# One block diagonal for both score products of a decoder layer, and a new placement of the front of each chunk

**Profile.** How to read it: one execution, slowest core, us unless ns; L and a number is a source line. 1 busy time by engine, 2 the same in 40 slices (tenths; PEclk the granted TensorE clock), 3 DMA queues, 4 the chain that set the end, 5 groups by cost and what they waited for, 6 DMA issues and landing times.

```text
span 664.3 us, 12034 instructions
## 1 busy us (share of the span) xinstructions
PE 506.6 (76%) x3232; PEld 344.8 (52%) x3232; DVE 353.6 (53%) x1077; ACT 317.1 (48%) x721; POOL 339.8 (51%) x426
## 2 busy tenths in 40 slices
PE   4526667777687887877877787887999999989940
PEld 3314335444353454444534352776778788777740
DVE  7314627567568486575574844355434444434426
ACT  5413536536555455364452233453555665555620
POOL 7210424538648376274472646465765556565530
PEclk9757859869689598696795665697999999999985
DMA  3252653845728527456155211111222431111119
GB/s 90 50 76 62 125 98 85 159 94 123 167 67 185 101 77 161 71 114 136 50 121 83 65 56 39 53 45 37 62 65 65 124 98 43 48 43 40 35 61 325
DMA packets 56272, 59.78 MB, mean 90 GB/s; under 512 B 8921, under 2 KB 37748, under 8 KB 56209
## 3 DMA queue, kind: packets, MB, share of 16 engines
q1 hardware_dynamic: 51888, 50.55, 34.1%
q0 software_dynamic: 4320, 8.47, 4.2%
HBM read 20.04 MB, written 13.71 MB: 51 GB/s over the span
## 4 chain that ended last, share of the span: by engine, by line
PE 50%; DVE 13%; DMA 12%; issue 11%; SPq 6%; POOL 4%; ACT 4%; POOLq 0%; DVEq 0%; ACTq 0%
DMA Qst<-ql 8%; PE pO L1430 6%; PE pT L1419 5%; PE pS L1408 5%; PE pO L1435 4%; PE pT L1324 4%; PE pA L1235 4%; PE pS L1302 4%; SPq L366 4%; PE pO L1338 3%; DVE mx L918 2%; PE pS L1409 2%; PE pS L1410 2%; PE pS L1411 2%; PE pA L1247 2%
## 5 line engine op out<-in xcount | busy, mean ns | idle before, releaser
L520 POOL TENSOR_SCALAR_AFFINE_SELECT PT<-PT 128x512 f32<-128x512 f32 x128 | 82.2, 642 | 165.7 <-ACT PT L744 165.2
L918 DVE TENSOR_REDUCE mx<-pS 128x4 f32<-128x512 f32 x128 | 88.0, 688 | 118.4 <-PE pS L1302 118.3
L604 POOL DMA_INDIRECT ys_scratch<-Vst,Qst x71 | 73.8, 1039 | 89.6 <-DVE Vst L1113 83.7
L744 ACT ACTIVATE PT<-pT 128x512 f32<-128x512 f32 x128 | 76.1, 595 | 79.0 <-PE pT L1324 77.1
L1302 PE MATMUL pS<-Kbd,Qst 128*128 128x512 f32 x128 | 66.3, 519 | 53.4 <-DMA Qst<-ql 26.5
L1324 PE MATMUL pT<-Qbd,Kst 128*128 128x512 f32 x128 | 79.8, 624 | 10.4 <-ACT mT L642 10.4
L1113 DVE SCALAR_TENSOR_TENSOR Vst<-pO,Qst,xnT 128x128 f32<-128x128 f32 x71 | 24.9, 351 | 97.4 <-ACT xnT L798 97.4
L557 POOL DMA_INDIRECT xs_scratch<-x3d,slot_i x64 | 65.1, 1018 | 12.5 <-issue 11.7
L1338 PE MATMUL pO<-PT,Vst 128*32 128x128 f32 x1024 | 66.8, 342 | 2.3 <-POOL PT L520 2.2
L788 ACT ACTIVATE PT<-pS 128x512 f32<-128x512 f32 x71 | 42.5, 599 | 45.8 <-PE pS L1411 45.8
L1302 PEld LDWEIGHTS pS<-Kbd,Qst 128*128 128x128 f32 x128 | 31.4, 245 | 62.9 <-issue 30.5
(11 more groups left out here) (193 smaller groups left out, 974.5 us busy)
## 6 DMA issues: line engine op xcount, KB each, us to landing
Kbd<-Kst SPq DMA_DIRECT2D x128, 48.0 KB
Qbd<-Qst SPq DMA_DIRECT2D x128, 48.0 KB
Qst<-xs_scratch SPq DMA_DIRECT2D x71, 65.0 KB, 1.9
Kst<-kh SPq DMA_DIRECT2D x16, 256.0 KB, 5.5
Qst<-qh SPq DMA_DIRECT2D x16, 256.0 KB, 5.6
w_stage<-in_L_ffn_w_dram SPq DMA_DIRECT2D x16, 256.0 KB, 2.9
X<-in_x_dram SPq DMA_DIRECT2D x8, 256.0 KB, 2.9
C<-in_ctx_dram SPq DMA_DIRECT2D x8, 256.0 KB, 4.4
```

Source lines behind the costliest of these rows:

```text
L520: pool.affine_select(out=v, in_=v, compare_op=ALU.is_ge, fill=0.0, base=0, pattern=[[0, HPG], [1, P]], channel_multiplier=-1).then_inc(kee ...
L604: pool.indirect_dma_start(ys, bass.IndirectOffsetOnAxis(xt[:, t % XT_RING, DEST:DEST + 1].bitcast(U32), 0), yt[:, t % YT_RING, :], None, b ...
L744: act.activation(PT[:, n % PT_RING, :], pT[n % 2][:, :], ACT.Exp, scale=SCALE_X).then_inc(exp_done, 1)
L918: dve.tensor_reduce(mx[:, k % 2, :, b], tiles(pS[n % 2]), AX_X, ALU.max).then_inc(max_done, 1)
```

**Starting point.**

| | before |
|---|---|
| time, median of 3 runs (range) | 667.13 us (665.12 to 667.36) |
| the profiled execution, its own time | 666.0 us |
| its span in the profile | 664.3 us |
| mean granted TensorE clock over the span | 0.816 of full |
| busy: PE, DVE, ACT, POOL | 506.6, 353.6, 317.1, 339.8 us |
| TensorE weight load (PEld) | 344.8 us |
| hardware DMA queue | 51,888 packets, 50.55 MB |
| share of the chain that ended last | PE 50%, DVE 13%, DMA 12%, issue 11%, SP's queue 6% |

**Reference program.**

```python
x = x + self_attention(layernorm(x))          # one head, softmax over axis 1
q = layernorm(x) @ w_q + b_q; k = ctx @ w_k + b_k; v = ctx @ w_v + b_v     # 16 heads of 8
scores = einsum('bhqd,bhkd->bhqk', q, k) / sqrt(8)
scores = where(causal, scores, -1e9)
x = x + (softmax(scores) @ v) @ w_o + b_o
p, e = top_k(softmax(layernorm(x) @ gate_w.T), 2)
hidden = relu(layernorm(x) @ w1[e] + b1[e])
x = x + sum_over_2(p * (hidden @ w2[e] + b2[e]))
```

**Change tried.**

- The transposed scores are formed from the block diagonal of the keys and the plain stacked queries: four products per unit, 128 columns each, one per head, in place of one of 512 columns. `Qbd` and its four transfers per group go away, and `Kbd` becomes a ring of four groups, not two.
- The maxima are written straight into rows 96 to 99 of the stacked queries, one row per head, as a single value each instead of a high and a low part; `mcol` and its two VectorE operations per group go away.
- The steps of the front and the back are placed by a table (`STEP_AT`, with exceptions for the first and the last chunks). The first slot is -46, it was -27; x is held twice, and x3d, slot_i too.
- The plain scores are 8 slots ahead, were 7, and are issued last in a slot. The tile copy `second_copy` goes from GpSimd to ScalarE. The expert weights are loaded straight to their place, six of sixteen before the first unit.
- `Vs`, `x1nT` and `AT` share other tiles than before; the mask's steps are 10 rows, were 8.

```diff
-LEAD = 7
-FIRST = -27
+LEAD = 8
 
 S0 = ALL_UNITS + 2
 LAST = S0 + TILES + 2
 
 VW = 48
 
-MB = 8
-STEP, DECAY = 1e30, 9 * math.log(2.0)
-PT_RING, SEL_RING = 4, 4
+
+MAXIMA = 96
+MASK = MAXIMA + HPG
+MB = 10
+BLOCKS = -(-P // MB)
+STEPS = MASK + BLOCKS
+STEP, DECAY = 1e30, 7 * math.log(2.0)
+KB_RING = 4
+PT_RING, SEL_RING = 3, 4
+
+SOON = 6
...
+STEP_AT = {
+    "load_x": -46, "first_stats": -43, "first_power": -42, "first_shift": -41, "first_apply": -41,
+    "xT": -37, "xT_copy": -36, "queries_T": -35, "queries_T_copy": -34, "self_scores": -32, "self_max": -31,
+    "self_exp": -31, "self_values": -28, "self_values_copy": -27, "self_PT": -27, "self_PT_copy": -26,
+    "load_c": -36, "context_T": -25, "context_T_copy": -24, "self_out": -23, "self_sum": -22, "keys": -22,
+    "keys_hi": -21, "keys_lo": -21, "second_stats": -21, "second_power": -20, "second_shift": -19, "second_apply": -19,
+    "x1T": -17, "add_bo": -17, "x1T_copy": -16, "stack_k": -16, "queries": -15, "queries_hi": -14, "queries_lo": -14,
+    "stack_q": -13, "cross_values": -13, "cross_values_copy": -12,
+    "turn_even": 14, "turn_odd": 19, "turn_back": 20, "project": 22, "residual": 23, "third_stats": 24, "store_x2": 24,
+    "destinations": 24, "third_power": 25, "third_shift": 26, "third_apply": 26, "x3T": 28, "second_copy": 28,
+    "x3T_copy": 29, "logits": 30, "top": 31, "gate_exp": 32, "choice": 32, "ranks": 40, "slots": 41,
+}
+
+OF_FIRST = {"context_T": -36, "context_T_copy": -35, "keys": -34, "keys_hi": -33, "keys_lo": -33, "stack_k": -32}
+
+OF_LAST = {"ranks": 33, "slots": 34, "counts": 35}
+SENDS, SENDS_OF_LAST = (42, 43, 45, 46, 48, 49, 50, 51), tuple(range(35, 43))
...
-        w_stage = sb("w_stage", [P, FF])
-
-        w_raw = w_stage[:, :].rearrange("p (i n) -> p i n", i=4)
-
-
-        X = sb("X", [P, NB, P])
+
+        lead_room = w1s[:, EXPERTS - 4:EXPERTS, 0, :].bitcast(F32)
+        w_raw = lead_room[:, 3, :].rearrange("p (i n) -> p i n", i=4)
+        mask_room = lead_room[:, 0, 0:3 * BLOCKS * MB].rearrange("p (i n) -> p i n", i=3)
+        within, of_q, of_k = (mask_room[:, i, :] for i in range(3))
+        of_heads = lead_room[:, 1, :].rearrange("p (j n) -> p j n", j=HPG)
+        bvT = lead_room[:, 2, 0:P]
+
+
+        X = sb("X", [P, 2, NB, P])
...
-        Kbd = sb("Kbd", [P, 2, HPG, NB, P], F32R)
-        Qbd = sb("Qbd", [P, 2, HPG, NB, P], F32R)
+        Kbd = sb("Kbd", [P, KB_RING, HPG, NB, P], F32R)
...
+        def weights_slot(n):
+
+            return n - 11 if n < SOON else UNITS * ((n - SOON) // 2) + (3, 5)[n % 2]
...
             def stack_k(c):
                 sp.wait_ge(kh_ready, c + 1)
                 sp.wait_ge(kl_ready, c + 1)
-                wait(sp, st_ps, UNITS * (c - 1))
+                if c >= 2:
+                    last = GROUPS * (c - 1) - 1
+                    sp.wait_ge(kbd_in[last % KB_RING], 16 * HPG * (last // KB_RING + 1))
                 stack_rows(Kst, c, (kh, kl, kh), kst_in[c % 2])
 
             def stack_q(c):
                 sp.wait_ge(qh_ready, c + 1)
+                wait(sp, st_ps, UNITS * (c - 1))
+                if c >= 2:
+                    sp.wait_ge(act_consts, 3)
+                    sp.dma_start(Qst[MAXIMA:MASK, c % 2, :, :].bitcast(F32),
+                                 Kst[MAXIMA:MASK, 0, :, :].bitcast(F32)).then_inc(qst_in[c % 2], 16)
+                stack_rows(Qst, c, (qh, qh), qst_in[c % 2])
                 sp.wait_ge(ql_ready, c + 1)
-                wait(sp, s_ps, UNITS * (c - 1))
-                stack_rows(Qst, c, (qh, qh, ql), qst_in[c % 2])
-
-            def spread(bd, stk, k, done):
+                sp.dma_start(Qst[64:96, c % 2, :, :].bitcast(F32), ql[:, :].bitcast(F32)).then_inc(qst_in[c % 2], 16)
+
+            def spread_k(k):
 
                 c, g = divmod(k, GROUPS)
+                if k == 0:
+                    sp.wait_ge(kbd_set, 1)
+                if k == KB_RING // 2:
+                    sp.wait_ge(dve_consts, 2)
+                sp.wait_ge(kst_in[c % 2], 48 * (c // 2 + 1))
+                wait(sp, st_ps, NB * (k + 1 - KB_RING))
                 for j in range(HPG):
-                    sp.dma_start(bd[j:96:HPG, k % 2, j, :, :].bitcast(F32),
-                                 stk[j:96:HPG, c % 2, g, :].bitcast(F32)).then_inc(done, 16)
-
-            def spread_k(k):
-                if k == 0:
-                    sp.wait_ge(kbd_set, 2)
-                sp.wait_ge(kst_in[(k // GROUPS) % 2], 48 * (k // GROUPS // 2 + 1))
-                wait(sp, s_ps, NB * (k - 1))
-                spread(Kbd, Kst, k, kbd_in[k % 2])
-
-            def spread_q(k):
-                if k == 0:
-                    sp.wait_ge(dve_consts, 2)
-                sp.wait_ge(qst_in[(k // GROUPS) % 2], 48 * (k // GROUPS // 2 + 1))
-                wait(sp, st_ps, NB * (k - 1))
-                spread(Qbd, Qst, k, qbd_in[k % 2])
+                    sp.dma_start(Kbd[j:96:HPG, k % KB_RING, j, :, :].bitcast(F32),
+                                 Kst[j:96:HPG, c % 2, g, :].bitcast(F32)).then_inc(kbd_in[k % KB_RING], 16)
 
             def maxima(k):
+                c, g = divmod(k, GROUPS)
                 sp.wait_ge(mT_ready, k + 1)
-                wait(sp, st_ps, NB * (k - 1))
-                sp.dma_start(Qbd[96:98, k % 2, :, :, :].bitcast(F32), mT[:, :].bitcast(F32)).then_inc(m_in[k % 2], 16)
-
-            def load_weights(n):
-                e, second = divmod(n, 2)
-                if n == 0:
-                    sp.wait_ge(setup_ps, 1)
-                    sp.wait_ge(perm_ready, 1)
-                wait(sp, w_lo, n)
-                dst = w_stage[:, :]
-                if second:
-                    dst, src = dst.rearrange("p (k h) -> p k h", k=KF), w2[e].rearrange("(k p) h -> p k h", p=P)
-                else:
-                    src = w1[e]
-                sp.dma_start(dst, src).then_inc(w_in, 16)
+                sp.dma_start(Qst[MAXIMA:MASK, c % 2, g, :].bitcast(F32), mT[:, :].bitcast(F32)).then_inc(m_in[k % 2], 16)
...
             for s in range(FIRST, LAST):
-                if (c := chunk_at(s, -31)) is not None and c > 0:
+                if (c := due("load_x", s)) is not None and c > 1:
                     load_x(c)
-                if (c := chunk_at(s, -30)) is not None and c > 1:
+                if (c := due("load_c", s)) is not None and c > 1:
                     load_c(c)
                 if (k := group_at(s, -3)) is not None:
                     maxima(k)
-                if (c := chunk_at(s, -15)) is not None:
+                if (c := due("stack_k", s)) is not None:
                     stack_k(c)
-                if (k := group_at(s, -11)) is not None:
+                if s == STACKED:
+                    for k in range(KB_RING):
+                        spread_k(k)
+                if (c := due("stack_q", s)) is not None:
+                    stack_q(c)
+                if (k := group_at(s, -12)) is not None and k >= KB_RING:
                     spread_k(k)
-                if (c := chunk_at(s, -11)) is not None:
-                    stack_q(c)
-                if s == -9:
-                    spread_q(0)
-                    spread_q(1)
-                if (k := group_at(s, -4)) is not None and k > 1:
-                    spread_q(k)
-                if (c := chunk_at(s, 20)) is not None:
+                if (c := due("store_x2", s)) is not None:
                     store_x2(c)
-                if s % 4 == 0 and 0 <= s // 4 < 2 * EXPERTS:
-                    load_weights(s // 4)
-                if chunk_at(s, 40) == EARLY_CHUNKS - 1:
+                for n in range(SOON, 2 * EXPERTS):
+                    if s == weights_slot(n) - 6:
+                        load_weights(n)
...
+            def second_copy(c):
+                act.wait_ge(xn_ready[2], c + 1)
+                copy(x3d[:, c % 2, 1, :, 0:P], x3d[:, c % 2, 0, :, 0:P]).then_inc(x3c_ready, 1)
...
-                copy(mT[:, :], pT[0][0:2 * HPG * NB, 0:P]).then_inc(mT_ready, 1)
+                act.activation(mT[:, :], pT[0][0:HPG * NB, 0:P], ACT.Copy, scale=-1.0).then_inc(mT_ready, 1)
...
             def unit_max(n):
                 k, b = divmod(n, NB)
                 dve.wait_ge(s_ps, n + 1)
+                if b == 0:
+                    wait(dve, mT_ps, k - 1)
                 dve.tensor_reduce(mx[:, k % 2, :, b], tiles(pS[n % 2]), AX_X, ALU.max).then_inc(max_done, 1)
-                if b == NB - 1:
-                    dve.wait_ge(max_done, n + 1)
-                    wait(dve, mT_ps, k)
-                    m = mx[:, k % 2, :, :].rearrange("p j b -> p (j b)")
-                    dve.tensor_scalar(mcol[:, 0, :].bitcast(F32R), m, -1.0, None, ALU.mult).then_inc(m_hi, 1)
-                    dve.wait_ge(m_hi, k + 1)
-                    dve.scalar_tensor_tensor(out=mcol[:, 1, :], in0=m, scalar=-1.0, in1=mcol[:, 0, :],
-                                             op0=ALU.mult, op1=ALU.subtract).then_inc(mcol_ready, 1)
...
             def scores(n):
```

(211 more changed lines are left out.)

264 lines of the change are left out of this document (91 added, 173 removed).

**After the run.** Change in run time: +8.9%.

The changed kernel takes 723.92 us (median of 4 runs, 718.14 to 728.52) against 666.12 us (4 runs, 664.78 to 667.36) for the kernel before: a ratio of 1.0886, 95% interval 1.0826 to 1.0945. It is 9% slower. The prediction was 649 us with a range up to 682 us.

A forecast was written before the change was run, and what follows sets the result against it. The prediction saw attention held by once-per-chunk hand-overs, TensorE busiest but not full. Chunks fall from 44.6 to about 41.5 us, 23 us over seven and a half: 667 - 23 + 5 = 649 us, 8 in 10 between 622 and 682.

The forecast's parts named there:

- The step that failed: Attention, SyncE's queue: with half the spreads gone, most of the 7.3 us stacked-query wait and its queueing leave, 8 to 10 us per chunk.
- The relief that was forecast: Attention chunks: waiting for the stacked queries and queueing ahead of it leave the path, 8 to 10 us per chunk.
- The clock of a fuller engine: TensorE in attention: once fuller, granted 0.85 to 0.9 instead of 0.77, so 34 us of work take 38 to 40 us.
- The term of the narrow products: TensorE in attention: four 128-column products take 1.08 us against 624 ns for one of 512, 7 us more per chunk.
- a longer start and these sends: Kernel's start and behind the last chunk: a longer start and later sends take 5 us off the gain.
- The rival in the forecast: Attention: clock stays 0.77, TensorE becomes the bound, chunks take 46 to 47 us, kernel about 685 us; slower given 0.26.

**Why the prediction was wrong.**

**The main cause is a queue held by one wait.** The changed kernel issues the loads of the odd expert weight blocks four slots before ScalarE splits the block before them, and each load waits for that split. SyncE issues its transfers in order, so everything behind the load stood too: the stacks and spreads of the keys, and the maxima. The queue was held 78.8 us in five waits; each time, TensorE then sat idle 8 to 11 us for maxima that stood in the backlog, and chunks 1 to 4 took 57 to 62 us in place of 44 to 45. With the odd splits moved from offset 5 to 10 (slots from a chunk's first unit), which puts each load behind the split that it waits for, and nothing else changed, the kernel took 673.25 us in place of 723.92: 50.7 of the 57.8 us lost. The kernel before, given only a wait that held the same queue 31.8 us, lost 30.6 us.

**The step that failed** is the one that let "most of the 7.3 us wait and the queueing ahead of it" leave the path, 8 to 10 us per chunk, so that a chunk would take 41.5 us. The wait for the stacked queries did leave (26.5 us before, 1.1 us after), but the queueing didn't: it came back ahead of the maxima, 47.6 us. The forecast counted how many transfers leave the queue, and put the new waits in that queue's list at nothing, without a reason. The change itself had both numbers: a load is issued six slots ahead of its own split, and for an odd block that is four slots ahead of the split it waits for. (The wait itself, on `w_hi`, is not among the lines of the diff that are shown.) The kernel before issued each load one slot behind the split that it waited for.

**Busy time grew as well.** With and without the held queue the stretch of the units has the same products (2175 records in each). TensorE was idle 86.7 us (403.3 - 316.6) with it and 47.0 us (340.3 - 293.3) without, busy 316.6 and 293.3 us. So 39.7 us of the 63.0 us between these two profiled runs are idle time, and 23.3 us are the same work at a mean granted clock of 0.69 in place of 0.76. That the idle time brought the clock down isn't shown: 7.4 of the 23.3 us lie in the seventh chunk, where no wait on the maxima stood, and in the kernel before, with its queue held, 23.9 us more of idle time came with only 5.3 us more of busy time. The spans of the two profiled runs lie further apart than the medians do (61.1 against 50.7 us).

**The relief that was forecast came in part.** Without the held queue TensorE is idle 47.0 us in the stretch; in the kernel before it was 79.5 us (346.0 - 266.5). That is 32.5 us less, 4 us per chunk, where 8 to 10 were forecast. In the kernel before, the waits for the stacked queries were only 2.2 to 4.8 us of TensorE's idle time per chunk, not the 7.3 us of the transfer. With the other waits ahead of the plain scores, most of which have no releaser in the profile, 43.3 us stood there; they are gone, and 14.1 us on the maxima and others before the front's products came in their place.

**The clock of a fuller engine was too high.** The forecast gave TensorE 0.85 to 0.9 once it was fuller. With the queue free it was fuller, busy 86% of the stretch in place of 77%, and the mean granted clock stayed at 0.76. In the seventh chunk, where nothing held the queue in either run, the same products took 42.0 us at 0.50 in the changed kernel and 37.6 us at 0.68 in the one with the queue freed.

**The term of the narrow products was too large, with the right sign.** The forecast took 269 ns for a product of 128 columns from the experts' stretch, hence 0.45 us more per unit and 56 us over the kernel. Measured with one product of 512 columns in place of the four: TensorE's busy time in the stretch 25.9 us lower, 0.20 us per unit, and the kernel 15.4 us faster (673.25 to 657.9), 0.12 us per unit. A mean duration isn't a product's share of the engine, for the products overlap: in the changed kernel 512 narrow ones at a mean of 331 ns add up to 169 us, and the engine was busy with them 99.2 us. The row that the forecast read shows it too: its 284 products were busy 41.3 us together, 0.145 us each, and four of these are 0.58 us, less than the 0.62 us of the wide one. That reading would have put the term near zero, and the measured one lies between the two. On the source of these durations the Trainium skill, Perfetto Trace Analysis, section Tensor Engine Instruction (MATMUL, LD_WEIGHTS), says that the end time that the profiler gives for TensorE is estimated, "a model, not a measurement". No run here tests that; what the trace shows is the overlap.

**What is left.** By its runs the kernel without the held queue is 1.1% slower than before (interval 0.7 to 1.5%; medians 673.25 and 664.57 us, measured together); its profiled run, one of its fastest, has a span only 1.4 us longer, so the profile explains little of that. In it the stretch of the units has 32.5 us less idle time and 26.8 us more busy time, begins 1.8 us later, and is followed by 4.9 us more (258.7 against 253.8 us). There TensorE waits once for a tile's load, 6.6 us, which it did not in the kernel before; that this comes from the last sends, which the new table places 7 slots later, fits but wasn't isolated. The forecast had 5 us for a longer start and these sends. With one wide product in place of the four the kernel took 657.9 us, ratio 0.9865 to before (0.9787 to 0.9943). That kernel computes other scores; it suggests that the new placement and the single block diagonal together help by 1.35%, less than the 2.3% that the narrow products took. Their shares weren't separated.

**The rival in the forecast** had TensorE as the bound at a clock of 0.77 and 685 us. Its clock came true with the queue free (0.76), but the narrow products added less work than it counted, and the kernel took 673.25 us. With the queue held the time went past the rival for another cause.

**What to carry to other kernels.**

A queue that issues in order is a schedule of waits, not a count of transfers. For every entry moved earlier, compare the slot at which it is issued with the slot at which its wait comes true; if the second is later, all that stands behind it is held until then. Here it helped little to take one urgent transfer out: with the queue still held and the maxima issued by ScalarE the kernel took 719.72 us against 723.92. Loads that nobody needs soon belong behind their condition. And a product's mean duration in a profile is no price for it: divide the busy time of its group by the count.

**What the runs showed of the hardware that was not expected.**

TensorE can be busy all the time by the profile and still be granted half its clock: in the changed kernel's seventh chunk it was busy 41.93 of 42.00 us at a clock of 0.50, which is 1.2 GHz, while the experts' stretch shows 75.08 of 80 us at 0.98, near 2.4 GHz. The clock fell at 379.5 us, and in the 6.9 us ahead of that, at full clock, the engine had been busy 4.87 us. The durations bear the low level out: elsewhere in this kernel's chain a plain score and the four products behind it take 0.43 and 0.40 us at full clock, 0.73 and 0.75 us at half. The Trainium skill, TensorE: Matmul & The Clock Gate, section What's actually happening, ties the lower level to an idle engine and the higher one to a busy one. The fall behind a partly idle stretch may fit that; that the clock stayed at 0.50 through a chunk in which the engine was busy all the time doesn't, if busy is what the profile calls busy. What differs between the two stretches wasn't isolated and stays open. The program alone doesn't decide it: with the queue free in the chunks before, the same products of the seventh chunk ran at 0.68 and took 37.6 us in place of 42.0:

```profile
330.70:368.30 37.60, 34.57 (x249) 24.69 (x248) 20.43 (x63) 14.31 (x31) 20.09 (x27) 0.68 0.31 67
```
